# Three norms whose centred tokens are transposed while the root is worked out, in a four-layer transformer kernel

## What was changed

In 2a VectorE subtracts the mean straight from the PSUM bank, in 2m from `x`, and in 3a `x` itself is transposed. The transposed tokens are copied to the new tile `xcT` (ScalarE in 2a and 3a, VectorE in 2m). TensorE multiplies the root's column, repeated 128 times, with the identity, so that every partition of a PSUM bank holds the root of each token along the free axis, and VectorE multiplies that bank with `xcT` into `hT`. The wait of TensorE for `x` ahead of the bias and shift products of layers 2 and 3 goes away; layer 3's shift product for V moves behind the transposition; ScalarE's table load moves ahead of the copies in 2a and behind the copy of the transposed tokens in 3a, and its copy of `x` in 2a moves behind that of the transposed tokens. 2a has one warm-up product less, 2m one more. The head of the diff, which only adds the tile `xcT` and three semaphores, is left out:

```diff
         def turn_bank(which):
             return 0 if which in ("0a", "2a", "3a") else 7
+
+        def spread_bank(which):
+            return {"2a": 1, "2m": 6, "3a": 4}[which]
 
         def wait_weights(eng, name):
             eng.wait_ge(w_loaded[next(i for i, load in enumerate(LOADS) if name in dict(load))], 16)
@@ -431,6 +436,8 @@
                 elif norm[0] == "3":
                     act.wait_ge(sum_done, sum_no(kind, layer))
                     nc.scalar.activation(square[:, :], bank(STREAM), ACT.Square, accum_out=sum_sq[:, :]).then_inc(sum_sq_ready, 1)
+                elif norm == "2a":
+                    act.wait_ge(xhat_ready, norm_no(norm))
                 else:
                     act.wait_ge(stats_read, norm_no(norm))
                 nc.scalar.activation(x[:, :], bank(STREAM), ACT.Copy).then_inc(x_ready, 1)
@@ -443,7 +450,7 @@
             def copy_turned(which):
 
                 act.wait_ge(turned, norm_no(which))
-                nc.scalar.activation(hT[:, :], bank(turn_bank(which)), ACT.Copy).then_inc(hT_ready, 1)
+                nc.scalar.activation(xcT[:, :], bank(turn_bank(which)), ACT.Copy).then_inc(xcT_ready, 1)
 
             def gelu(layer):
                 m = (0, 2).index(layer)
@@ -477,9 +484,9 @@
             act.wait_ge(mod_ready, 1)
             n = NORMS.index("1s")
             nc.scalar.activation(hs[:, :], bank(7), ACT.Silu, scale=mod_a[:, n:n + 1], bias=mod_b[:, n:n + 1]).then_inc(hs_ready, 1)
-            copy_x("out", 1, "2a")
             table("natural_log_exp_and_others")
             copy_turned("2a")
+            copy_x("out", 1, "2a")
 
             attention(2)
             table("sqrt_and_others")
@@ -487,8 +494,8 @@
             table("gelu_and_others")
             gelu(2)
             copy_x("down", 2, "3a")
+            copy_turned("3a")
             table("natural_log_exp_and_others")
-            copy_turned("3a")
             attention(3)
             table("silu_and_others")
             copy_x("out", 3, "3m")
@@ -513,12 +520,27 @@
                 if which[0] == "3":
                     dve.wait_ge(sum_sq_ready, ("3a", "3m").index(which) + 1)
                     nc.vector.tensor_scalar(base[:, :], sum_sq[:, :], D * EPS3 * EPS3, None, ALU.max).then_inc(var_ready, 1)
+                    if which == "3a":
+                        return
                     dve.wait_ge(rstd_ready, root_no(which))
                     dve.wait_ge(x_ready, x_copies)
                     nc.vector.tensor_scalar(xhat[:, :], src, rstd[:, :], None, ALU.mult).then_inc(xhat_ready, 1)
                 else:
                     nc.vector.bn_stats(bn[:, :], stats_src).then_inc(stats_read, 1)
                     dve.wait_ge(stats_read, norm_no(which))
+                    if which == "2m":
+                        nc.vector.bn_aggr(mv[:, :], bn[:, :]).then_inc(var_ready, 1)
+                        dve.wait_ge(var_ready, norm_no(which))
+                        dve.wait_ge(x_ready, x_copies)
+                        nc.vector.tensor_scalar(xhat[:, :], src, mv[:, 0:1], None, ALU.subtract).then_inc(xhat_ready, 1)
+                        dve.wait_ge(std_ready, ACT_ROOTS.index(which) + 1)
+                        nc.vector.reciprocal(rstd[:, :], std[:, :]).then_inc(inv_std_ready, 1)
+                        return
+                    if which == "2a":
+                        link(nc.vector.bn_aggr(mv[:, :], bn[:, :]))
+                        nc.vector.tensor_scalar(base[:, :], mv[:, 1:2], EPS, None, ALU.add).then_inc(var_ready, 1)
+                        nc.vector.tensor_scalar(xhat[:, :], stats_src, mv[:, 0:1], None, ALU.subtract).then_inc(xhat_ready, 1)
+                        return
                     if which in ACT_ROOTS:
                         nc.vector.bn_aggr(mv[:, :], bn[:, :]).then_inc(var_ready, 1)
                         dve.wait_ge(std_ready, ACT_ROOTS.index(which) + 1)
@@ -537,9 +559,14 @@
                 normalise(which, bank(STREAM), x[:, :], sum_no(kind, layer))
 
             def modulate(which):
-                dve.wait_ge(turned, norm_no(which))
                 if which in MCOL:
-                    nc.vector.tensor_copy(hT[:, :], bank(turn_bank(which))).then_inc(hT_ready, 1)
+                    if which == "2m":
+                        dve.wait_ge(turned, norm_no(which))
+                        link(nc.vector.tensor_copy(xcT[:, :], bank(turn_bank(which))))
+                    else:
+                        dve.wait_ge(xcT_ready, ("2a", "3a").index(which) + 1)
+                    dve.wait_ge(spread, list(MCOL).index(which) + 1)
+                    nc.vector.tensor_tensor(hT[:, :], bank(spread_bank(which)), xcT[:, :], ALU.mult).then_inc(hT_ready, 1)
                     return
                 n = NORMS.index(which)
                 if which == "3m":
@@ -633,12 +661,14 @@
             conditions(bank(0, 4), "bcond2m", 4, 4).then_inc(cnd_ready, 1)
 
             normalise_sum("out", 1, "2a")
+            modulate("2a")
             attention(2)
             normalise_sum("out", 2, "2m")
             modulate("2m")
 
 
             normalise_sum("down", 2, "3a")
+            modulate("3a")
             attention(3)
             normalise_sum("out", 3, "3m")
             modulate("3m")
@@ -668,8 +698,20 @@
 
             def turn(which, idle):
                 keep_warm(idle, turn_bank(which))
-                pe.wait_ge(xhat_ready, norm_no(which))
+                if which == "3a":
+                    pe.wait_ge(x_ready, sum_no("down", 2))
+                    nc.tensor.transpose(bank(turn_bank(which)), x[:, :], ident).then_inc(turned, 1)
+                    return
+                pe.wait_ge(xhat_ready, norm_no(which) - (NORMS.index(which) > NORMS.index("3a")))
                 nc.tensor.transpose(bank(turn_bank(which)), xhat[:, :], ident).then_inc(turned, 1)
+
+            def spread_roots(which):
+
+                if which == "2m":
+                    pe.wait_ge(inv_std_ready, 1)
+                else:
+                    pe.wait_ge(rstd_ready, root_no(which))
+                mm(bank(spread_bank(which)), rstd[:, :].broadcast_to([T, D]), ident).then_inc(spread, 1)
 
             def add_x(kind, layer):
 
@@ -694,8 +736,6 @@
                 if layer == 3:
                     pe.wait_ge(mask_ready, 1)
                     masks(range(1, NR // 2 + 1))
-                if layer:
-                    pe.wait_ge(x_ready, sum_no("out", 1) if layer == 2 else sum_no("down", 2))
                 if layer == 2:
                     per_feature(K_BANK, row("bk2"))
                     per_feature(Q_BANK, row("bq2"))
@@ -708,12 +748,17 @@
                     pe.wait_ge(mod_ready, mod_no(which))
                     mm(bank(K_BANK), wcol(f"k{layer}"), shift_b, start=layer == 3, stop=False)
                     mm(bank(Q_BANK), wcol(f"q{layer}"), shift_b, start=layer == 3, stop=False)
-                    mm(bank(V_BANK), shift_b, wcol(f"v{layer}"), start=layer == 3, stop=False)
+                    if layer == 2:
+                        mm(bank(V_BANK), shift_b, wcol(f"v{layer}"), start=False, stop=False)
                 turn(f"{layer}a", IDLE["norm", layer, "a"])
                 if layer == 3:
+                    mm(bank(V_BANK), shift_b, wcol("v3"), stop=False)
+                if layer != 3:
+                    keep_warm(IDLE["modulate", layer, "a"] - (layer == 2), 3)
+                if layer:
+                    spread_roots(f"{layer}a")
+                if layer == 3:
                     masks([NR - 1])
-                else:
-                    keep_warm(IDLE["modulate", layer, "a"], 3)
                 pe.wait_ge(hT_ready, hT_no(f"{layer}a"))
                 if layer == 0:
                     wait_weights(pe, "q0")
@@ -755,7 +800,7 @@
 
                 if layer == 3:
                     masks([0])
-                keep_warm(IDLE["scores"] - (layer == 3), 4)
+                keep_warm(IDLE["scores"] - (layer == 3), 4 if layer == 3 else 3)
                 pe.wait_ge(k_head_ready, a + 1)
                 pe.wait_ge(q_round_ready, a + 1)
                 for r in range(NR):
@@ -811,6 +856,9 @@
                     for c in range(FC):
                         mm(bank(c), wcol("up2", c), mod_b[:, n:n + 1].broadcast_to([D, T]), stop=False)
                 turn(f"{layer}m", IDLE["norm", layer, "m"])
+                if layer == 2:
+                    keep_warm(1, 5)
+                    spread_roots("2m")
                 add_x("down", layer)
                 keep_warm(IDLE["modulate", layer, "m"], 5)
                 pe.wait_ge(hT_ready, hT_no(f"{layer}m"))
```

More of the change, by code:

```diff
@@ L144, in build @@
         hT = sb("hT", [D, T])
+        xcT = sb("xcT", [D, T])
         q_round = sb("q_round", [D, T], F32R)
@@ L217, in build @@
         stats_read = sem("stats_read")
+        xcT_ready, inv_std_ready, spread = sem("xcT_ready"), sem("inv_std_ready"), sem("spread")
         var_ready, rstd_ready = sem("var_ready"), sem("rstd_ready")
```

## What the kernel has to compute

```python
def _layernorm(x, w, b):                       # layer 2
    mu = jnp.mean(x, axis=-1, keepdims=True)
    var = jnp.var(x, axis=-1, keepdims=True)
    return (x - mu) * jax.lax.rsqrt(var + EPS) * w + b
# layer 2, x: 128 tokens x 128 features, 16 heads of 8
xn = _modulate(_layernorm(x, ln1_w, ln1_b), shift_a, scale_a)     # norm "2a"
q, k, v = xn @ wq + bq, xn @ wk + bk, xn @ wv + bv
x = x + (softmax(q k^T / sqrt(8)) v) @ wo + bo
xn = _modulate(_layernorm(x, ln2_w, ln2_b), shift_f, scale_f)     # norm "2m"
x = x + gelu(xn @ w1 + b1) @ w2 + b2
# layer 3
norm = jnp.maximum(jnp.linalg.norm(x, axis=-1, keepdims=True) * 128 ** -0.5, EPS)
h = x / norm * norm_w * scale + shift                             # norms "3a", "3m"
x = x + attention(h); x = x + mlp(h of the new x)
```

## Where the time went without the edit

| | us |
|---|---|
| time, median of 3 runs (lowest, highest) | 72.41 (72.13, 75.02) |
| the profiled execution's own time | 72.29 |
| span of its slowest core (core 0; granted clock 0.951) | 70.3 |
| spans of the other cores | 65.9 to 69.4 |
| TensorE busy | 58.4 (83%) |
| ScalarE busy, of it 11 table loads | 35.0 (50%), 14.1 |
| VectorE busy | 27.3 (39%) |
| GpSimd busy, of it 6 roots of 128x1 | 17.1 (24%), 3.4 |
| mean of one transposition, 128x128 f32, on TensorE | 0.333 |
| mean of one root on GpSimd | 0.573 |

### Its profile

One profiled execution on the slowest core, in us unless ns is written; L12 is line 12 of the kernel. 1 busy time (PEld: TensorE's weight loads), 2 busy tenths in 40 slices (PEclk: granted clock), 3 DMA queues, 4 the chain that ended last, 5 costly groups with the idle time before them and its releaser, 6 DMA issues.

```text
span 70.3 us, 1324 instructions; the slowest of 8 cores (65.9 to 70.3 us)
## 1 busy us (share of the span) xinstructions
PE 58.4 (83%) x513; PEld 41.1 (59%) x513; DVE 27.3 (39%) x79; ACT 35.0 (50%) x77; POOL 17.1 (24%) x45
## 2 busy tenths in 40 slices
PE   5979799985099994999869799998978799993970
PEld 2336358953078981986356359884945368642950
DVE  3235890045004034745232895034032880104330
ACT  3580519096400744281273509697693429680620
POOL 1860400059404314002582400011050400014000
PEclk9999999999555599999999999999999999999999
DMA  0874999999994000000000000000000000000001
GB/s 2 124 181 119 216 225 152 218 311 295 329 341 164 0 0 0 0 0 14 0 0 0 0 5 0 0 0 0 9 0 0 0 0 0 9 0 0 0 0 37
DMA packets 2518, 4.84 MB, mean 69 GB/s; under 512 B 464, under 2 KB 1232, under 8 KB 2512
## 3 DMA queue, kind: packets, MB, share of 16 engines
q1 hardware_dynamic: 2304, 4.73, 25.9%
q10 hardware_dynamic: 144, 0.02, 0.2%
q0 software_dynamic: 64, 0.00, 0.1%
HBM read 4.69 MB, written 0.07 MB: 68 GB/s over the span
## 4 chain that ended last, share of the span: by engine, by line
PE 39%; DMA 21%; issue 13%; DVE 8%; POOL 5%; SPq 5%; ACT 4%; POOLq 1%
PE psum L654 36%; DMA w<-weights 21%; PE psum L672 3%; POOL rstd L317 2%; SPq L287 2%; POOL q_head L345 2%; DVE bn L520 2%; DVE xhat L532 2%; DVE xhat L518 1%; DVE hT L551 1%; ACT x L436 1%; POOLq L93 1%; ACT q_round L409 1%; ACT hs L479 1%; SPq L300 1%
## 5 line engine op out<-in xcount | busy, mean ns | idle before, releaser
L654 PE MATMUL psum<-const-bfloat16-1.0 128*128 128x512 bf16 x47 | 15.6, 437 | 1.1 <-PEq L984 0.8
L397 ACT ACT_TABLE_LOAD x11 | 14.1, 1283 | 1.3 <-PEq L984 1.2
L317 POOL TENSOR_TENSOR rstd<-base,minus_half 128x1 f32<-128x1 f32 x6 | 3.4, 573 | 19.7 <-DVE base L515 11.4
L579 DVE TENSOR_REDUCE neg_max<-psum 128x4 fp32r<-128x512 f32 x12 | 7.4, 683 | 0.6 <-PE psum L654 0.6
L654 PEld LDWEIGHTS psum<-const-bfloat16-1.0 128*128 128x128 bf16 x47 | 5.2, 116 | 4.1 <-issue 2.4
L654 PEld LDWEIGHTS psum<-ident_r,neg_max 128*128 128x128 f32 x48 | 5.6, 190 | 2.3 <-DVE neg_max L579 1.5
L405 ACT ACTIVATE probsT<-psum 128x512 f32<-128x512 f32 x8 | 4.1, 602 | 4.5 <-PE psum L654 4.5
L654 PE MATMUL psum<-hT,w 128*128 128x128 f32 x32 | 5.6, 322 | 0.8 <-DVE hT L551 0.8
L654 PE MATMUL psum<-ident_r,neg_max 128*128 128x128 f32 x48 | 6.0, 277 | 0.0
L654 PEld LDWEIGHTS psum<-hT,w 128*128 128x128 f32 x32 | 4.8, 225 | 1.9 <-DVE hT L551 1.9
L452 ACT ACTIVATE hid<-psum,vec 128x128 f32<-128x128 f32 x8 | 2.6, 368 | 5.1 <-PE psum L654 4.9
(11 more groups left out here) (129 smaller groups left out, 96.7 us busy)
## 6 DMA issues: line engine op xcount, KB each, us to landing
w<-weights SPq DMA_DIRECT2D x3, 512.0 KB, 11.3
w<-weights SPq DMA_DIRECT2D x3, 256.0 KB, 7.7
w<-weights SPq DMA_DIRECT2D x2, 384.0 KB, 10.4
wide<-wide_rows SPq DMA_DIRECT2D x1, 576.0 KB, 7.4
w<-weights SPq DMA_DIRECT2D x1, 320.0 KB, 4.0
w<-weights SPq DMA_DIRECT2D x1, 192.0 KB, 4.0
const<-constants SPq DMA_DIRECT2D x1, 136.0 KB, 2.4
w<-weights SPq DMA_DIRECT2D x1, 128.0 KB, 3.5
```

What stands on the lines that cost most here:

```text
L317: nc.gpsimd.tensor_tensor(rstd[:, :], base[:, :], minus_half[:, :], ALU.pow).then_inc(rstd_ready, 1)
L397: nc.scalar.preload_act_table_set(functions)
L579: nc.vector.tensor_reduce(neg_max[:, r, :], bank(r, BANK).rearrange("p (i k) -> p i k", i=NI), AX.X, ALU.max, negate=True)\
L654: return nc.tensor.matmul(out, lhsT, rhs, start=start, stop=stop)
```

## Measured

The edit saved 3.8% of the run time.

| | before | after |
|---|---|---|
| median (lowest, highest), us | 72.44 (72.13, 75.02), 4 runs | 72.23 (69.41, 72.70), 4 runs |
| single times, us | 72.41, 72.13, 75.02, 72.48 | 72.06, 72.40, 69.41, 72.70 |
| ratio, as timed | | 0.962, 95% interval 0.9537 to 0.9703 |
| profiled execution, us | 72.29 | 69.41 |
| span of its slowest core, us | 70.3 | 67.5 |

The ratio says 3.8% faster, while the medians lie 0.2 us apart. The ratio compares undisturbed executions alone: it took those of the kernel before near 72.3 us for undisturbed, although the profiled one has two single cores that fell to half clock, and of the changed kernel only 69.41 us and one more of 69.77 us, in which no core fell.

The account below looks back on a forecast made before the run. The prediction saw one chain of small dependent operations around each of three norms. Splitting it was to gain 0.25, 0.05 and 0.3 us, in sum 0.6 us off 72.41: 71.8 us, range 71.2 to 72.5.

Parts of the forecast that it names:

- fixed base: Whole kernel: the time before, 72.41 us, from which the forecast gain of 0.6 us was subtracted to give 71.8 us.
- First attention norm: Layer 2, ahead of attention: without the wait for x and with early transposition, projections start near 37.9 instead of 38.19; gain 0.25 us.
- the product that spreads the root: Layer 2's norm ahead of attention: TensorE product started by about 37.15, estimated at 0.33 us, followed by a 0.30 us multiplication.
- MLP norm: Ahead of layer 2's MLP: projections start near 48.7 instead of 48.75; gain 0.05 us.
- subtraction 0.4 us earlier: Norm before layer 2's MLP: subtraction alone starts once x is copied, about 47.20 instead of 47.63.
- 0.35 us more behind it: Norm before layer 2's MLP: transposition, copy, spread and multiplication cost about 0.35 us more than transposition and copy.
- Third norm: Layer 3, ahead of attention: transposing x needs no root, projections start about 53.15 instead of 53.45; gain 0.3 us.
- shift products: Layer 3's attention norm: with masks they occupy TensorE until about 52.0, though transposing x needs no root.
- The table load of 1.28 us: Layer 3's attention norm: moved from 51.55 to near 52.65, ending near 53.9, just before the first query copy wants it.

## Looking back

### Why the prediction missed the time and the size of the gain

**The main cause of the measured 3.8%.** It is not the change. It is a stretch of about 6 us in which TensorE runs at half clock on single cores, ahead of everything that was changed. The ratio sets executions of the kernel before near 72.3 us, of which the profiled one has the stretch, against two of the changed kernel, 69.41 and 69.77 us, that don't. Before, core 0 spent 70.3 us at a mean clock of 0.951; TensorE had been busy 0.78 of 2 us between 16 and 18 us while it waited for layer 0's weights, and the granted clock was 0.50 from 18 to 24 us. After, all eight cores had full clock and 65.5 to 67.5 us, as the cores at full clock had before. Measured again side by side, the two kernels had a ratio of 1.0002 (0.9856 to 1.0147), with medians of 73.21 us for the changed kernel and 72.82 us for the one before. Core by core, 50 of 96 had fallen (a mean clock of 0.976 or less) in the changed kernel and 68 of 136 in the one before, so the change doesn't visibly shift how often a core falls.

Two more things tie the time to the clock. In the kernel before with nothing but products filled into those waits, two of four executions had no core at half clock and took 70.27 and 70.50 us; the other two, 72.88 and 73.55 us, had fallen cores. In the profiled one of 70.27 us a core that got its weights at nearly the same time reached the first changed norm 2.2 us earlier. The changed kernel with the same products had no fallen core in four executions and took 70.07 to 71.19 us. And over all 50 executions of all kernels whose clocks are on record, the 8 without a fallen core took 69.41 to 71.19 us, and the 42 with one took 71.55 to 75.24 us, each time with a fallen core as the slowest.

This is what the Trainium skill describes (TensorE: Matmul & The Clock Gate, "HAM oscillation — how this bites in real kernels"): a wait for a DMA lets the clock gate throttle TensorE, and the work behind it starts cold. The trace agrees in kind, 0.50 granted behind the waits. It isn't certain for each wait: one core waited 1.75 us for weights at full clock and kept it. Why weights arrive as they do on each core stays open, and so does why one set of executions has fewer falls than another.

**The step that failed for the time.** The prediction took 72.41 us as a fixed base and subtracted 0.6 us. The base held 2 to 3 us that come and go with single cores' clocks. The page and the view by core showed this beforehand: core 0 at 0.951 and 70.3 us beside neighbours at 1.000 and 67.5 us. The median of four changed runs, 72.23 us, lay in the range of 71.2 to 72.5; the two executions in which no core fell, 69.41 and 69.77 us, lay below it.

**First attention norm: right in its gain, partly by luck.** Forecast: TensorE no longer waits for the copy of x, transposes early, and the projections start 0.25 us earlier. Measured: the stage fell from 2.86 to 2.60 us on every core. Two steps were off and cancelled out: the product that spreads the root was taken as 0.33 us, a transposition, and took 0.49 us, but it started 1.65 us behind the statistics (34.22 - 32.57) where the forecast had 1.83 us (37.15 - 35.32), since it waited for the root alone.

**MLP norm: wrong, and this ate the gain.** Forecast: subtraction 0.4 us earlier, 0.35 us more behind it, gain 0.05 us. Measured: 2.19 us became 2.51, a loss of 0.31 us. The subtraction did start 0.35 us earlier, 0.72 us behind the statistics (44.25 - 43.53) where it had been 1.07 us (47.63 - 46.56). But GpSimd's addition of the bias to the same x started at that moment, and the subtraction took 0.51 us; the transposition came only 0.18 us earlier (1.29 us behind the statistics, before 1.47). With the addition held back the subtraction took 0.29 us and the norm 2.29 us. The steps behind the transposition grew from 0.72 to 1.22 us, by 0.50 instead of 0.35: the warm-up product ahead of the spread (0.19 us: without it the norm took 2.32 us) and the spread's own length. Put back as it was, the norm took 2.19 us again.

**Third norm: right in its gain.** Forecast gain 0.3 us, measured 0.25. The way there differed: the forecast kept TensorE busy with shift products until 1.0 us behind the square's start (52.0 - 50.99), but those for key and query now ran while x was copied, so the transposition started 0.68 us behind it (48.97 - 48.29), and the root alone released the spread. The table load of 1.28 us, moved later, ended 0.39 us ahead of its first use. A part of this gain needs no split of the norm. Before, the scaling of x took 0.47 us beside GpSimd's addition to the same x, and its end released the transposition; a subtraction of the same size took 0.29 us alone. So about 0.18 of the 0.25 us (an estimate from these two figures) may be the collision that the new form avoids. The kernel before with that addition held back was not run, so this share is not shown.

**Last norm: not foreseen.** The change also swapped two waits of VectorE, for the modulation and for the transposed tokens. With the awaited one last, the step behind it started later: 64.54 - 64.17 = 0.37 us from the transposition's start before, 61.67 - 61.23 = 0.44 us after. With the old order (and the MLP norm put back, in the same kernel) the last stretch took 5.65 us again instead of 5.72. It isn't the MLP norm's timing that it follows: in the two kernels in which that norm took 2.29 and 2.32 us, the last stretch stayed at 5.72 us.

**Sum.** 0.26 - 0.31 + 0.25 - 0.07 = 0.13 us gained, where 0.6 was forecast: more than four times too much. The change is worth 0.2% of 72 us, as the stages show it; the 3.8% of the ratio is the clock.

### What to carry to other kernels

Before a gain is judged by its time, look at the granted clock of each core in both profiles, and compare the stages that the change touches from a common event to the next: here they agree to 0.03 us on eight cores, while whole times scatter by 3 us. Splitting a norm so that the transposition needs no root gained 0.25 us in each of the two norms whose root comes last. In the third, whose root is quick (2m), it lost 0.31 us; there a collision with GpSimd cost 0.22 us and a warm-up product 0.19 us. Without either of these alone the norm was still slower than before (2.29 and 2.32 against 2.19 us); without both it might be as fast or a little faster, which no run here shows. When an operation of VectorE is moved earlier, see what GpSimd does at that moment.

### What the runs showed of the hardware

- GpSimd's work can hold up VectorE's: a 128x128 f32 tensor_scalar of VectorE on x took 0.29 us alone and 0.51 us beside GpSimd's addition, which took 0.45 us both times; it ended 0.08 us after that addition's end (44.76 and 44.68). In the kernel before, the scaling in the third norm took 0.47 us beside such an addition and again ended 0.08 us after it (52.70 and 52.62). The Trainium skill (SBUF — State Buffer, "SBUF: two separate sides") states that the two share one port pair as an exclusive lock held for a whole instruction, which VectorE needs in a two-port mode or with two inputs in SBUF. The trace agrees that one had to wait for the other, but not in full: a subtraction of 0.29 us that began only behind GpSimd's end would have ended at 44.97. Which mode VectorE was in, no run here shows.
- A column of roots, repeated 128 times, times the identity in f32 takes two records and 0.38 to 0.49 us from the start of the first to the end of the last (0.49 us behind an idle TensorE, 0.38 us behind other work); a transposition of the same size has one record of 0.27 to 0.33 us at full clock.
- Of two waits in a row on VectorE, it cost 0.07 us that the one satisfied last stood last (0.44 against 0.37 us from the transposition's start to the next step).
- How long TensorE waits for weights doesn't alone decide its clock. A core that waited 0.54 us and then 0.95 us fell to half clock (mean clock 0.951); another, in the kernel with GpSimd's addition held back, waited 0.53 us and then 1.03 us and kept full clock, as did one that waited once for 1.75 us.
